# Scores of the 17 remaining queries: high and low parts in one stationary operand; inverse norm of the fourth image's tiles apart

## What was changed

Scores of the 17 queries: the low part of their xw is no longer written beside the low parts of the tiles but into the same operand as the high part, 32 columns further on. One stationary operand of 49 columns gives high by high in PSUM rows 0 to 16 and low by high in rows 32 to 48; with high by low there are four matmuls per image for this tile, before six. VectorE copies rows 32 to 48 to SBUF and adds rows 0 to 16; the maximum and the exponential read the sum. The low part of the projection is two VectorE instructions per chunk, before one.

Every fourth image: the inverse norm of the two tiles and that of the 68 rows are two GpSimd instructions with two semaphores, and the two tiles are added to h ahead of the feed-forward's last gate; the normalisation of the next 68 rows moves from GpSimd to ScalarE. In all odd images VectorE takes both low parts of the projection ahead of the second and third piece of the pixels' low part.

```diff
@@ -44,6 +44,8 @@
     K_REM = COPIES * REM_PAD
     FF_WIDE = MAIN + RROWS
     T_WIDE = 3 * P
+    LO_AT = MAIN + REM_PAD
+    STACKED = REM_PAD + REM
     P_WIDE = MAIN + K_REM
 
     PAIR = 2
@@ -217,6 +219,7 @@
         rstd = [sb(f"rstd{i}", [P, T + 1]) for i in range(2)]
         neg_mean = [sb(f"minus_mean{i}", [P, T + 1]) for i in range(2)]
         shift = [sb(f"minus_mean_rstd{i}", [P, T + 1]) for i in range(2)]
+        s_rem = sb("scores_rem", [REM, tokens])
         nmax = sb("minus_max", [P, T + 1])
         den = sb("denominator", [P, T + 1])
         rden = sb("one_over_denominator", [P, QUAD, T + 1])
...
@@ -487,10 +492,7 @@
                 nc.gpsimd.tensor_scalar(xn[par][:, t, :], h[par][:, t, :], rstd[0][:, t:t + 1],
                                         shift[0][:, t:t + 1], ALU.mult, ALU.add).then_inc(normed[0], 1)
 
-            def normalise_x_rem(uses_before):
-                if uses_before is not None:
-                    pool.wait_ge(transposed, uses_before)
-                    pool.sem_inc(pool_passed, 1)
+            def normalise_x_rem():
                 nc.gpsimd.tensor_scalar(xn_next[:, :], h_next[:, :], rstd[0][0:RROWS, T:T + 1],
                                         shift[0][0:RROWS, T:T + 1], ALU.mult, ALU.add).then_inc(normed_rem[0], 1)
 
@@ -520,13 +522,15 @@
                 nc.gpsimd.tensor_copy(u_rem[:, :, :, REM * j:REM * (j + 1)], uT[:, :, :, MAIN:tokens].bitcast(F32)
                                       ).then_inc(u_rem_set, 1)
 
-            def inverse_norm(n, rem, quad):
-                a = cols(rem)
+            def inverse_norm(n):
+                a = cols(False)
                 pool.wait_ge(squared, T * n + T)
-                if rem:
-                    pool.sem_inc(pool_passed, 1)
-                    pool.wait_ge(squared_rem, quad + 1)
                 nc.gpsimd.tensor_tensor(rnorm[:, a], ssq[:, a], neg_half[:, a], ALU.pow).then_inc(rnorm_done, 1)
+
+            def inverse_norm_rem(quad):
+                a = slice(T, T + 1)
+                pool.wait_ge(squared_rem, quad + 1)
+                nc.gpsimd.tensor_tensor(rnorm[:, a], ssq[:, a], neg_half[:, a], ALU.pow).then_inc(rnorm_rem_done, 1)
 
             def hid_lo(m, m_par, c, ff_cols):
                 pool.wait_ge(hid_hi, HC * m + c + 1)
...
@@ -556,18 +560,16 @@
                     inverse_std_and_shift(0, n + 1, s.last_j, s.quad + 1)
                     for t in range(T):
                         normalise_x(s.m_par, t)
-                    if s.last_j:
-                        normalise_x_rem(s.start)
                 low(1)
                 if not s.last_j:
                     low(2)
                 gather_u_rem(n, s.j)
+                inverse_norm(n)
                 if s.last_j:
                     low(2)
-                    low(3)
-                inverse_norm(n, s.last_j, s.quad)
-                if not s.last_j:
-                    low(3)
+                low(3)
+                if s.last_j:
+                    inverse_norm_rem(s.quad)
                 low(4)
                 low(5)
                 inverse_std_and_shift(1, n, s.last_j, s.quad)
...
@@ -703,8 +705,17 @@
             def scores(n, t):
                 if t == 0:
                     pe.wait_ge(proj_split, DC * n + DC)
-                if t == T and above_zero(T * n - 1):
-                    pe.wait_ge(y_done, T * n - 1)
+                if t == T:
+                    if above_zero(T * n - 1):
+                        pe.wait_ge(y_done, T * n - 1)
+                    stacked = [tT[0][:, c, MAIN:MAIN + STACKED] for c in range(DC)]
+                    nc.tensor.matmul(ab[T][0:STACKED, 0:wide], stacked[0], xT[0][:, 0, :], start=True, stop=False)
+                    for c in range(DC):
+                        nc.tensor.matmul(ab[T][0:REM, 0:wide], tT[0][:, c, MAIN:tokens], xT[1][:, c, :],
+                                         start=False, stop=False)
+                    nc.tensor.matmul(ab[T][0:STACKED, 0:wide], stacked[1], xT[0][:, 1, :], start=False, stop=True
+                                     ).then_inc(scored, 1)
+                    return
                 for c in range(DC):
                     done = mm3(ab[t][:, 0:wide], [q[:, c, t * P:(t + 1) * P] for q in tT],
                                [q[:, c, :] for q in xT], c == 0, c == DC - 1)
@@ -1057,7 +1068,7 @@
             def exponentials(n, t):
                 r = Q_ROWS[t]
                 act.wait_ge(maxed, (T + 1) * n + t + 1)
-                nc.scalar.activation(probs[0:r, t, 0:tokens], ab[t][0:r, 0:tokens], ACT.Exp,
+                nc.scalar.activation(probs[0:r, t, 0:tokens], s_rem[:, :] if t == T else ab[t][0:r, 0:tokens], ACT.Exp,
                                      bias=nmax[0:r, t:t + 1], accum_out=den[0:r, t:t + 1]).then_inc(exped, 1)
 
             def probs_hi(key, use, bank):
@@ -1078,6 +1089,12 @@
                 act.wait_ge(shifted[1], n + 1)
                 nc.scalar.activation(z_rem[:, :], h2_rem, ACT.Identity, bias=shift[1][0:RROWS, T:T + 1],
                                      scale=rstd[1][0:RROWS, T:T + 1]).then_inc(normed_rem[1], 1)
+
+            def normalise_x_rem(n, uses_before):
+                act.wait_ge(transposed, uses_before)
+                act.wait_ge(shifted[0], n + 1)
+                nc.scalar.activation(xn_next[:, :], h_next[:, :], ACT.Identity, bias=shift[0][0:RROWS, T:T + 1],
+                                     scale=rstd[0][0:RROWS, T:T + 1]).then_inc(normed_rem[0], 1)
 
             def x_part(n, par, t):
                 if t == 0:
@@ -1171,10 +1188,12 @@
                 high(2)
                 if s.refill:
                     fill_hi(0, s.use("fill0"), s.bank("fill0"))
+                if s.ahead and s.last_j:
+                    normalise_x_rem(n + 1, s.start)
                 squares(n, 0)
                 high(3)
+                tanhs(4)
                 squares(n, 1)
-                tanhs(4)
                 if s.ahead:
                     for f in range(DC):
                         x_tokens_hi(f, s.next_j, s.use(f"x{f}"), s.bank(f"x{f}"))
@@ -1285,8 +1304,11 @@
                 lo_part(xT[1][:, f, 0:upto], tp[bank][:, 0:upto], xT[0][:, f, 0:upto], tp_hi, his, tp_split)
 
             def projection_lo(n, f):
-                lo_part(tT[1][:, f, 0:tokens], ab[f][:, 0:tokens], tT[0][:, f, 0:tokens], proj_hi, DC * n + f + 1,
-                        proj_split)
+                dve.wait_ge(proj_hi, DC * n + f + 1)
+                nc.vector.tensor_tensor(tT[1][:, f, 0:MAIN], ab[f][:, 0:MAIN], tT[0][:, f, 0:MAIN].bitcast(F32),
+                                        ALU.subtract)
+                nc.vector.tensor_tensor(tT[0][:, f, LO_AT:LO_AT + REM], ab[f][:, MAIN:tokens],
+                                        tT[0][:, f, MAIN:tokens].bitcast(F32), ALU.subtract).then_inc(proj_split, 1)
 
             def weighed_lo(n, f):
                 lo_part(uT[:, 1, f, :], ab[f][:, 0:tokens], uT[:, 0, f, :], u_hi, DC * n + f + 1, u_split)
@@ -1294,7 +1316,14 @@
             def maxima(n, t):
                 r = Q_ROWS[t]
                 dve.wait_ge(scored, (T + 1) * n + t + 1)
-                nc.vector.tensor_reduce(nmax[0:r, t:t + 1], ab[t][0:r, 0:tokens], AX_X, ALU.max,
+                src = ab[t][0:r, 0:tokens]
+                if t == T:
+                    nc.vector.tensor_copy(s_rem[:, :], ab[T][REM_PAD:STACKED, 0:tokens]).then_inc(rem_summed, 1)
+                    src = s_rem[:, :]
+                    dve.wait_ge(rem_summed, 2 * n + 1)
+                    nc.vector.tensor_tensor(src, ab[T][0:REM, 0:tokens], src, ALU.add).then_inc(rem_summed, 1)
+                    dve.wait_ge(rem_summed, 2 * n + 2)
+                nc.vector.tensor_reduce(nmax[0:r, t:t + 1], src, AX_X, ALU.max,
                                         negate=True).then_inc(maxed, 1)
 
             def probs_lo(key, his, bank):
@@ -1317,9 +1346,7 @@
 
             def add_attended_rem(quad, n):
                 dve.wait_ge(rden_moved, 16 * (n + 1))
-                dve.sem_inc(dve_passed, 1)
                 dve.wait_ge(rem_copied, 32 * (quad + 1))
-                dve.sem_inc(dve_passed, 1)
                 dve.wait_ge(attended_rem, quad + 1)
                 nc.vector.scalar_tensor_tensor(y_rem, A_REM[0:RROWS, 0:dim], rden_rem[:, 0:1], xn_rem, ALU.mult, ALU.add
                                                ).then_inc(y_rem_done, 1)
@@ -1330,7 +1357,8 @@
                 nc.vector.scalar_tensor_tensor(h2[par][:, t, :], y[:, t, :], rnorm[:, t:t + 1],
                                                h[par][:, t, :], ALU.mult, ALU.add).then_inc(h2_done, 1)
 
-            def add_normed_rem():
+            def add_normed_rem(quad):
+                dve.wait_ge(rnorm_rem_done, quad + 1)
                 nc.vector.scalar_tensor_tensor(h2_rem, y_rem, rnorm[0:RROWS, T:T + 1], h_rem[:, :],
                                                ALU.mult, ALU.add).then_inc(h2_rem_done, 1)
 
...
@@ -1496,25 +1522,26 @@
```

(25 more changed lines are left out.)

## What the kernel has to compute

```python
h = concat([patches @ W_embed + b_embed + pos_embed, txt], axis=1)      # 64 x 273 x 256
xn = layernorm(h)
q, k, v = xn @ Wq.T, xn @ Wk.T, xn @ Wv.T
attended = softmax(q @ k.T) @ v
y = attended + xn
h = h + y / norm(y)                    # norm over the 256 columns
z = layernorm(h)                       # feed-forward: hidden width 768
h = h + (silu(z @ w_gate.T / 127) * (z @ w_up.T / 127)) @ w_down.T / 127
```

## The kernel as it stood

| what | value |
|---|---|
| time, median of 3 runs | 1622.75 us (1620.81 to 1623.58) |
| profiled execution: time | 1622.32 us |
| profiled execution: span | 1620.5 us |
| TensorE busy | 1543.9 us (95%), 11985 matmuls |
| VectorE busy | 1149.8 us (71%), 3048 instructions |
| ScalarE busy | 953.3 us (59%), 2733 instructions |
| GpSimd busy | 791.7 us (49%), 1572 instructions |
| chain that ended last, by engine | TensorE 77%, VectorE 10%, issue 5%, ScalarE 4%, GpSimd 3% |
| mean granted TensorE clock | 0.988 |

### Profiler output for the unedited kernel

The page is one execution under the profiler, slowest core; times in us unless marked ns, Lnnn a source line. Parts: engine busy times, 40 slices in busy tenths (PEclk is TensorE's granted clock), DMA queues, the critical chain, the costliest instruction groups (busy, mean ns, idle before and its releaser), DMA issues.

```text
span 1620.5 us, 40257 instructions
## 1 busy us (share of the span) xinstructions
PE 1543.9 (95%) x11985; PEld 1508.1 (93%) x11985; DVE 1149.8 (71%) x3048; ACT 953.3 (59%) x2733; POOL 791.7 (49%) x1572
## 2 busy tenths in 40 slices
PE   5699999999999999999999999999999999999996
PEld 4599999999999999999999999999999999999986
DVE  3677777776777777677777777777676777767774
ACT  3465665665566566565666566566556656656552
POOL 1244545554544554544554455555454465454453
PEclk9899999999999999999999999999999999999998
DMA  6110212110121211112111021211012121111000
GB/s 168 44 42 16 59 47 57 50 46 26 36 60 48 56 45 33 42 40 60 48 48 48 15 57 47 57 47 50 25 37 60 48 56 46 31 44 42 29 19 15
DMA packets 44159, 74.78 MB, mean 46 GB/s; under 512 B 7060, under 2 KB 41176, under 8 KB 41432
## 3 DMA queue, kind: packets, MB, share of 16 engines
q1 hardware_dynamic: 44120, 74.28, 17.5%
HBM read 47.85 MB, written 17.89 MB: 41 GB/s over the span
## 4 chain that ended last, share of the span: by engine, by line
PE 77%; DVE 10%; issue 5%; ACT 4%; POOL 3%; DMA 1%; DVEq 0%; POOLq 0%; ACTq 0%; SPq 0%
PE attention L619 12%; PE attention L620 11%; PE attention L621 11%; PE feed_forward L757 10%; PE feed_forward L758 9%; PE transposing L624 8%; PE feed_forward L789 5%; PE feed_forward L792 5%; PE transposing L643 3%; DVE h_mid L1330 2%; DVE bn L1339 1%; DVE feed_forward_parts L1387 1%; POOL hid_T_lo L533 1%; ACT z_norm L1069 1%; PE attention L735 1%
## 5 line engine op out<-in xcount | busy, mean ns | idle before, releaser
L533 POOL TENSOR_TENSOR hid_T_lo<-feed_forward_parts,hid_T_hi 128x256 fp32r<-128x256 f32 (+1 forms) x384 | 296.9, 780 | 101.9 <-ACT hid_T_hi L1019 97.7
L1387 DVE SCALAR_TENSOR_TENSOR feed_forward_parts<-feed_forward_parts,feed_forward 128x256 f32<-128x256 f32 (+1 forms) x378 | 163.6, 433 | 93.5 <-ACT feed_forward_parts L1101 89.8
L1396 DVE TENSOR_TENSOR feed_forward_parts<-feed_forward_parts,feed_forward 128x256 f32<-128x256 f32 (+1 forms) x378 | 162.1, 429 | 91.6 <-PE feed_forward L758 79.9
L757 PE MATMUL feed_forward<-z_T_hi,w_up_T_hi 128*128 128x256 f32 (+1 forms) x756 | 221.1, 311 | 3.6 <-DVE feed_forward_parts L1387 3.5
L472 POOL TENSOR_TENSOR minus_mean<-mean_var,minus_one 128x2 f32<-128x2 f32 (+1 forms) x128 | 24.9, 194 | 387.2 <-DVE mean_var L1349 319.8
L757 PE MATMUL feed_forward<-z_T_hi,w_gate_T_hi 128*128 128x256 f32 (+1 forms) x756 | 213.8, 301 | 0.0
L789 PE MATMUL feed_forward<-w_down_T_hi,hid_T_hi 128*128 128x256 f32 (+1 forms) x846 | 207.9, 286 | 1.7 <-POOL hid_T_lo L533 1.7
L792 PE MATMUL feed_forward<-w_down_T_hi,hid_T_lo 128*128 128x256 f32 (+1 forms) x846 | 205.0, 282 | 0.0
L758 PE MATMUL feed_forward<-z_T_lo,w_up_T_hi 128*128 128x256 f32 (+1 forms) x756 | 203.8, 288 | 0.0
L758 PE MATMUL feed_forward<-z_T_lo,w_gate_T_hi 128*128 128x256 f32 (+1 forms) x756 | 203.5, 288 | 0.0
L1019 ACT ACTIVATE hid_T_hi<-feed_forward_parts 128x256 fp32r<-128x256 f32 (+1 forms) x384 | 164.5, 428 | 60.0 <-DVE feed_forward_parts L1396 59.9
(11 more groups left out here) (181 smaller groups left out, 4867.8 us busy)
## 6 DMA issues: line engine op xcount, KB each, us to landing
raw_pixels<-in_x SPq DMA_DIRECT2D x32, 1176.0 KB
out_h<-result SPq DMA_DIRECT2D x64, 256.0 KB, 2.1
x_rem_stacked<-x_split_rem_hi SPq DMA_DIRECT2D x128, 32.0 KB, 1.9
h<-in_txt SPq DMA_DIRECT2D x64, 60.0 KB, 1.8
x_rem_stacked<-x_split_rem_lo SPq DMA_DIRECT2D x64, 32.0 KB, 2.3
h_rem_next<-in_txt SPq DMA_DIRECT2D x64, 17.0 KB
result<-x_norm_rem_next SPq DMA_DIRECT2D x16, 68.0 KB
h_rem<-h_rem_next SPq DMA_DIRECT2D x16, 68.0 KB
```

The lines of the kernel that those rows point to most:

```text
L533: nc.gpsimd.tensor_tensor(hidT[1][:, c, 0:ff_cols], hid[HID(m_par, c)][:, 0:ff_cols], hidT[0][:, c, 0:ff_cols].bitcast(F32), ALU.subtract) ...
L757: nc.tensor.matmul(dst, weights[0], right[0], start=start, stop=False)
L1387: nc.vector.scalar_tensor_tensor(ga[c % 2][:, 0:ff_cols], th[c % 2][:, 0:ff_cols], 1.0, (bank or fb[(2 * c) % 3])[:, 0:ff_cols], ALU.add, ...
L1396: nc.vector.tensor_tensor(hid[HID(m_par, c)][:, 0:ff_cols], ga[c % 2][:, 0:ff_cols], (bank or fb[(2 * c + 1) % 3])[:, 0:ff_cols], ALU.mult ...
```

## On the chip

The edit cost 2.8% of the run time.

| | median, us | runs | ratio to before (95% interval) |
|---|---|---|---|
| before | 1622.41 | 4 (1620.81 to 1623.58) | |
| after | 1667.64 | 4 (1666.74 to 1668.38) | 1.0279 (1.0261 to 1.0297) |

The changed kernel is 45 us slower. The mean granted clock is nearly the same, 0.988 before and 0.987 after. First the page of after: the busy lines (busy us, share, instructions) and the queues that bring instructions (packets, MB, share).

A forecast was written before the change was run, and what follows sets the result against it. TensorE, busy 95% of the span, was taken to set the time. 48 us of added waiting less 16 us of matmuls and 15 us of removed wait made 17 us slower: 1640 us, range 1608 to 1653.

The forecast's parts named there:

- The wait for the third exponential: Between scores and transposes: copy and addition ahead of the maximum delay TensorE's third transpose, 0.75 us an image, 48 us.
- the same sum: Waiting per image: exponential 1.2 us later, 0.23 earlier start, transpose reached 0.25 earlier, slack 0.4; forecast 0.8 us.
- The even images, taken to have more slack: Wait for the third exponential: even images may have more slack, so 0.75 us for 64 images was taken.
- The saved matmuls: TensorE, scores of the 17 queries: two of six products removed, starts 0.12 to 0.13 us apart, 16 us over 64 images.
- The wait at every fourth image: TensorE's 15 stops for the projection's low part, 18.6 us; VectorE reaches it sooner, 15 us counted as gained.
- the sum, 48 - 16 - 15 = 17 us: Whole kernel: added waiting less saved matmuls and removed wait, 17 us slower; slower by over 0.2% given 0.72.

The follow-up runs named there:

- without the sum: Changed kernel without VectorE's copy and addition; maximum and exponential of the 17 queries read PSUM rows 0 to 16, one product left out: 1589.49 us.
- new order alone: Changed kernel with the 17 queries' scores as before (six matmuls, one low part of the projection, no sum), keeping the order at every fourth image: 1596.11 us.
- the two instructions aside: Changed kernel, 109 empty instructions ahead of the loop, copy and addition replaced by two dependent additions behind the maximum, into a tile nobody reads: 1594.88 us.

## Afterwards

### Why the prediction was wrong: it had the waiting, and not the return to the loop's head

The forecast was 1640 us (1608 to 1653), slower; it was 1667.64. The parts, as the runs split them:

| part | forecast, us | measured, us | from |
|---|---|---|---|
| new order at every fourth image, and of VectorE's low parts | -15 | -26.8 | that order alone: 1596.1 against 1622.9 |
| two matmuls less per image, low part split | -16 | -6.6 | added to it, without the sum: 1589.5 |
| copy and addition ahead of the third maximum | +48 | +43.1 | put in, with the loop's place mended: 1632.6 |
| VectorE's stop at its loop's head | none | +35.0 | the changed kernel as it is: 1667.6 |

**The main cause is two costs, 43 us of waiting for the third exponential and 35 us from VectorE's stop at each return to its loop's head, against gains of 33.** The first was forecast and the second wasn't.

*The wait for the third exponential (forecast 0.75 us an image): right.* VectorE's copy and addition stand between the matmuls and the maximum, TensorE's transpose of the probabilities needs the exponential, and TensorE's order has nothing left to put between. Taken out (which leaves one product out of these scores), the two instructions gave 43.1 us, 0.67 us for each of 64 images; two of nearly the same length put behind the maximum, off the chain, cost only 5. That the size came close is partly luck: dependent VectorE instructions were taken as 0.61 us apart, and in the trace the copy, the addition and the maximum start 0.47 and 0.46 us apart. With these the same sum, 0.93 - 0.23 + 0.25 - 0.4, gives 0.55 us an image, 35 us; what makes up the other 8 us is open. The even images, taken to have more slack, paid as much as the odd ones.

*The saved matmuls (forecast 16 us): too large.* Two starts 0.127 us apart were counted for all 64 images. In even images the next thing TensorE does is a transpose into a PSUM bank from which VectorE still takes z's low part; TensorE's weight loads wait 9.8 us longer there (14.8 against 5.0 us), and 6.6 us are left: odd images became 0.2 us shorter, even ones not at all.

*The wait at every fourth image (forecast 15 of 18.6 us): right in kind, too small.* With the new order alone the kernel took 1596.1 us, 26.8 less. The gain falls on the image with the 68 rows, 1.5 us in each. The 18.6 us were the idle time in front of matmuls, whose ends the profile models; in front of the weight loads the same wait is 21.8 us, and another of 6.9 us, for the gate's product, ended as well, while others grew.

*The step that failed is the sum, 48 - 16 - 15 = 17 us: it held only work and waits between engines, and took the return to the loop's head at nothing.* Its three terms measured 43.1 - 6.6 - 26.8 = 9.7 us, and the kernel with these alone (the loop shifted by 112 empty instructions) took 1632.6 us, inside the range. What was missing is that the change makes VectorE's loop longer (357 to 370 instructions in the built program) and moves its start (200 to 214 instructions from the start of VectorE's own code). After that VectorE stands for 2.4 to 2.7 us at each of the 13 returns to the loop's head, 32.8 us in all, TensorE waits some 2 us each time for z's low part, and the instruction queue moves 83 packets instead of 18, 5 more for each return; one of the five starts within each stop. The kernel before, with nothing changed but 40 empty instructions (each only adds to a semaphore) ahead of the loop, showed the same: 83 packets, stops of 2.4 to 2.7 us, 1647.8 us in place of 1622.9. The changed kernel with 112 such instructions ahead of its loop lost the stop: 19 packets, 1632.6 us in place of 1667.6.

The Trainium skill, page "Runtime: NRT & Kernel Launch", section "Instruction fetch mechanics", says that a taken branch whose target isn't among the pages at hand forces a fetch of the target by DMA, and that the engine stands meanwhile. The trace agrees in kind: each stop falls on the loop's return, a packet of the instruction queue starts within it, and VectorE goes on 2.0 to 2.2 us behind that packet's start. In size it differs: the page gives pieces of 16 KiB, and here q14's packets have 0.68 MB / 83 = 8.2 KB each (those of the other instruction queue, q8, 0.34 / 21 = 16 KB); the measurement decides.

The stops cost 24.9 us in the shifted kernel before and 35.0 us in the changed one. In the changed one TensorE's weight loads wait 29.8 us; some 3 us more come from three of the 13 returns, where TensorE ran at 1.2 GHz for a while after the wait, and some 3 us from a shorter stop of VectorE, 0.25 us, in the third image of each round. What stays open is why the clock fell behind these three waits alone, and what VectorE waits for in the shorter stop.

### What to carry to other kernels

Work taken from the busiest engine pays only if nothing longer comes into the chain it waits for next: 0.25 us of matmuls were bought with 0.67 us of waiting, though the other engine had time enough. Before counting a gain in full, look at what the engine does right after the place that gets shorter, and whether that is ready so early. In a kernel with loops look also at the program's length on each engine: a gap at the loop's head whose named releaser had long been done, together with more packets on the instruction queue, points to code that is fetched again; here another place for the loop took it away, and so did a loop 8 instructions shorter that began 6 earlier.

### What the runs showed that was not expected

A loop's place in the program alone can cost 1.5%: 40 instructions run once, in idle time, cost 24.9 us, and 112 run once gained 35. How VectorE's loop lay in each kernel and what the queue moved:

| kernel | instructions ahead of the loop, in VectorE's code | in the loop | q14 packets | stop at the head |
|---|---|---|---|---|
| before | 200 | 357 | 18 | no |
| new order alone | 200 | 354 | 18 | no |
| without the sum | 208 | 362 | 18 | no |
| changed | 214 | 370 | 83 | 2.41 to 2.66 us |
| before, shifted | 240 | 357 | 83 | 2.39 to 2.66 us |
| changed, fitted | 326 | 370 | 19 | no |
| the two instructions aside | 326 | 370 | 19 | no |

Neither length nor start decides alone: 370 instructions stop at a start of 214 and not at 326, and 357 stop at 240 and not at 200. Idle time in front of weight loads came nearer to what a wait of TensorE cost than idle time in front of matmuls: 25.0 us against 22.2 in the shifted kernel before, where 13 returns at full clock cost 1.9 us each, 25 us.
